# A new order of steps, written out, on the four engines of an eight-core attention and expert stack

### What is the reference?

```python
x = x + L0_xcond(ctx, layernorm(x), lens, pt, W_a, W_c)      # windowed attention, tanh
x = x + L0_ffn(layernorm(x), ...)    # 8 experts of 512, gelu, top 2 weigh them, layernorm behind
x = x + L1_xcond(layernorm(x), ctx, ctx, tau, delta, ...)    # 16 heads of 8
x = x + L1_ffn(layernorm(x), ...)    # 16 small gated experts and a shared one, silu
x = x + L2_xcond(layernorm(x), ctx, ctx, tau, delta, ...)
x = x + L2_ffn(layernorm(x), ...)    # 8 experts of 512, relu
x = x + L3_xcond(layernorm(x), ctx, ctx, tau, delta, ...)
x = x + L3_ffn(layernorm(x), ...)    # 8 experts of 512, gelu
# a head attention: softmax((q k^T * tau + delta) / sqrt(8)) v, then @ Wo^T + bo
# an expert layer:  sum_e comb[:, e] * (act(x @ W1[e] + b1[e]) @ W2[e] + b2[e])
```

### Which lines change?

The scheduler (`steps`, `plan`, `kept_warm`, the table of urgencies) is removed, and the program of each engine is written out as calls of the same functions, with the same waits, in another order. The loads and the functions themselves are unchanged. `exp_table()`, an activation that has no use but to have the exponential's table loaded, stood behind layer 0's last gelu and now stands inside layer 2. The calls of `warm` are 18 in place of 19. On each engine the order differs in many places; these are the stretches at the first attention and the gated layer, and one of the last layer:

```diff
-URGENCY = {('pool', 'experts_root', 0, 0): 4, ...}
-def plan(): ...
-def kept_warm(tensor, ended, todo): ...
 def build(nc, t, out):
-    order, _ = plan()
...
-            for name, *args in order["pool"]:
-                do[name](*args)
+            ...
+            key_bias(0)
+            weights(0, 1)
+            pair_keys(1)
+            pair_keys(2)
+            for n in range(3):
+                keys(0, n)
+            post_root(0)
+            heads_root(0, 0)
+            query_bias(1)
+            pair_queries(0)
+            pair_queries(1)
+            ...
-            for name, *args in order["scalar"]:
-                do[name](*args)
+            ...
+            for k in range(4):
+                gelu(0, 1, 7, k)
+            exp(0, 0, 0)
+            exp(0, 0, 1)
+            keys(1, 0)
+            keys(1, 1)
+            heads_front(0, 1)
+            queries(0, 1)
+            experts_front(1, 0)
+            ...
-            for name, *args in order["vector"]:
-                do[name](*args)
+            ...
+            inverse(0, 0)
+            divide(0, 0)
+            queries(0, 1)
+            project(0, 0)
+            experts_stats(1, 0)
+            values(1)
+            experts_apply(1, 0)
+            maxima(0, 1, 0)
+            maxima(0, 1, 1)
+            silu_step(0, 0)
+            up(0, 0)
+            shift(0, 1)
+            ...
-            for name, *args in order["tensor"]:
-                do[name](*args)
+            ...
+            for k in range(4):
+                out_expert(0, 1, 7, k)
+            scores(0, 0)
+            keys(1)
+            output(0, 0, 0)
+            den(0, 0, 0)
+            den(0, 0, 1)
+            heads_front(0, 1)
+            output(0, 0, 1)
+            queries(0, 1)
+            project(0, 0)
+            values(1)
+            maxima(0, 1)
+            warm(1)
+            experts_front(1, 0)
+            warm(1)
+            swish(0, 0)
+            logits(1, 0)
+            shift(0, 1)
+            swish(0, 1)
+            swish(0, 2)
+            scores(0, 1)
+            swish(0, 3)
+            swish(0, 4)
+            den(0, 1, 0)
+            den(0, 1, 1)
+            output(0, 1, 0)
+            weigh(0, 0)
+            output(0, 1, 1)
+            weigh(0, 1)
+            weigh(0, 2)
+            project(0, 1)
+            for n in range(3):
+                down(0, n)
+            experts_front(1, 1)
+            warm(2)
+            ...
+            logits(3, 0)
+            for k in range(4):
+                hidden(3, 0, 1, k)
+            out_expert(3, 0, 0, 0)
+            out_expert(3, 0, 0, 1)
+            for k in range(4):
+                hidden(3, 0, 2, k)
+            heads_front(2, 1)
+            ...
```

More of the change, by code:

```diff
@@ new lines, in _ @@
+            for k in range(4):
+                gelu(0, 0, 0, k)
+            gate(0, 0)
+            for k in range(4):
+                gelu(0, 0, 1, k)
+            for k in range(3):
+                gelu(0, 0, 2, k)
+            comb_turned(0, 0)
+            gelu(0, 0, 2, 3)
+            for k in range(4):
+                gelu(0, 0, 3, k)
+            keys(0, 0)
+            for k in range(4):
+                gelu(0, 0, 4, k)
+            experts_front(0, 1)
+            keys(0, 1)
+            for k in range(4):
+                gelu(0, 0, 5, k)
@@ new lines, in _ @@
+            gate(0, 1)
+            for k in range(4):
+                gelu(0, 0, 6, k)
+            for k in range(4):
+                gelu(0, 0, 7, k)
+            for k in range(4):
+                gelu(0, 1, 0, k)
+            for k in range(4):
+                gelu(0, 1, 1, k)
+            gelu(0, 1, 2, 0)
+            gelu(0, 1, 2, 1)
+            comb_turned(0, 1)
+            gelu(0, 1, 2, 2)
+            gelu(0, 1, 2, 3)
+            for k in range(4):
+                gelu(0, 1, 3, k)
@@ new lines, in _ @@
+            for k in range(4):
+                gelu(0, 1, 4, k)
+            heads_front(0, 0)
+            gelu(0, 1, 5, 0)
+            gelu(0, 1, 5, 1)
+            queries(0, 0)
+            gelu(0, 1, 5, 2)
+            gelu(0, 1, 5, 3)
+            for k in range(4):
+                gelu(0, 1, 6, k)
+            for k in range(4):
+                gelu(0, 1, 7, k)
+            exp(0, 0, 0)
+            exp(0, 0, 1)
+            keys(1, 0)
+            keys(1, 1)
+            heads_front(0, 1)
@@ new lines, in _ @@
+            for n in range(3):
+                spread_comb(1, n)
+            gates(1, 3)
+            gates(1, 4)
+            exp(1, 0, 0)
+            exp(1, 0, 1)
+            keys(2, 0)
+            keys(2, 1)
+            experts_front(2, 0)
+            for k in range(4):
+                gelu(2, 0, 0, k)
+            heads_front(1, 1)
+            gate(2, 0)
+            for k in range(4):
+                gelu(2, 0, 1, k)
+            queries(1, 1)
+            comb_turned(2, 0)
+            for k in range(4):
+                gelu(2, 0, 2, k)
@@ new lines, in _ @@
+            for k in range(4):
+                gelu(2, 0, 3, k)
+            gelu(2, 0, 4, 0)
+            exp(1, 1, 0)
+            exp(1, 1, 1)
+            for k in range(1, 4):
+                gelu(2, 0, 4, k)
+            for k in range(4):
+                gelu(2, 0, 5, k)
+            gelu(2, 0, 6, 0)
+            gelu(2, 0, 6, 1)
+            exp_table()
+            gelu(2, 0, 6, 2)
+            gelu(2, 0, 6, 3)
+            experts_front(2, 1)
+            for k in range(4):
+                gelu(2, 0, 7, k)
@@ new lines, in _ @@
+            gate(2, 1)
+            for k in range(4):
+                gelu(2, 1, 0, k)
+            for k in range(4):
+                gelu(2, 1, 1, k)
+            comb_turned(2, 1)
+            heads_front(2, 0)
+            queries(2, 0)
+            for k in range(4):
+                gelu(2, 1, 2, k)
+            for k in range(4):
+                gelu(2, 1, 3, k)
+            for k in range(4):
+                gelu(2, 1, 4, k)
+            exp(2, 0, 0)
+            exp(2, 0, 1)
+            for k in range(4):
+                gelu(2, 1, 5, k)
@@ new lines, in _ @@
+            for k in range(4):
+                gelu(2, 1, 6, k)
+            gelu(2, 1, 7, 0)
+            experts_front(3, 0)
+            for k in range(1, 4):
+                gelu(2, 1, 7, k)
+            gelu(3, 0, 0, 0)
+            gelu(3, 0, 1, 0)
+            gate(3, 0)
+            heads_front(2, 1)
+            queries(2, 1)
+            gelu(3, 0, 2, 0)
+            gelu(3, 0, 3, 0)
+            gelu(3, 0, 4, 0)
+            exp(2, 1, 0)
+            exp(2, 1, 1)
+            gelu(3, 0, 5, 0)
@@ new lines, in _ @@
+            window_align(1)
+            experts_apply(0, 0)
+            route(0, 0)
+            one_hot(0, 0)
+            window_add(1)
+            experts_stats(0, 1)
+            for k in range(3):
+                add_expert(0, 0, k)
+            experts_apply(0, 1)
+            b2(0, 0)
+            add_expert(0, 0, 3)
+            values(0)
+            route(0, 1)
+            add_expert(0, 0, 4)
+            one_hot(0, 1)
+            for k in range(5, 8):
+                add_expert(0, 0, k)
@@ new lines, in _ @@
+            post_stats(0)
+            add_expert(0, 1, 0)
+            post_scale(0)
+            post_apply(0)
+            heads_stats(0, 0)
+            add_expert(0, 1, 1)
+            heads_apply(0, 0)
+            add_expert(0, 1, 2)
+            b2(0, 1)
+            add_expert(0, 1, 3)
+            queries(0, 0)
+            add_expert(0, 1, 4)
+            maxima(0, 0, 0)
+            add_expert(0, 1, 5)
+            maxima(0, 0, 1)
+            add_expert(0, 1, 6)
+            shift(0, 0)
@@ new lines, in _ @@
+            heads_apply(1, 0)
+            silu_step(1, 0)
+            up(1, 0)
+            route(1, 1)
+            one_hot(1, 1)
+            queries(1, 0)
+            silu_step(1, 1)
+            up(1, 1)
+            silu_step(1, 2)
+            up(1, 2)
+            maxima(1, 0, 0)
+            maxima(1, 0, 1)
+            shift(1, 0)
+            silu_step(1, 3)
+            up(1, 3)
+            silu_step(1, 4)
+            up(1, 4)
+            weigh(1, 0)
+            weigh(1, 1)
+            inverse(1, 0)
@@ new lines, in _ @@
+            divide(1, 0)
+            project(1, 0)
+            experts_stats(2, 0)
+            weigh(1, 2)
+            experts_apply(2, 0)
+            down(1)
+            heads_stats(1, 1)
+            heads_apply(1, 1)
+            route(2, 0)
+            one_hot(2, 0)
+            queries(1, 1)
+            values(2)
+            add_expert(2, 0, 0)
+            maxima(1, 1, 0)
+            add_expert(2, 0, 1)
+            maxima(1, 1, 1)
+            shift(1, 1)
+            add_expert(2, 0, 2)
@@ new lines, in _ @@
+            b2(2, 0)
+            add_expert(2, 0, 3)
+            inverse(1, 1)
+            divide(1, 1)
+            add_expert(2, 0, 4)
+            project(1, 1)
```

(298 more changed lines are left out.)

633 lines of the change are left out of this document (236 added, 397 removed).

### What does the profiler show before the change?

The page is one execution under the profiler, slowest core; times in us unless marked ns, Lnnn a source line. Parts: engine busy times, 40 slices in busy tenths (PEclk is TensorE's granted clock), DMA queues, the critical chain, the costliest instruction groups (busy, mean ns, idle before and its releaser), DMA issues.

```text
span 170.9 us, 4859 instructions; the slowest of 8 cores (169.3 to 170.9 us)
## 1 busy us (share of the span) xinstructions
PE 162.0 (95%) x1846; PEld 150.1 (88%) x1846; DVE 86.3 (51%) x272; ACT 89.6 (52%) x243; POOL 41.6 (24%) x124
## 2 busy tenths in 40 slices
PE   7999999999999899897999999999999899999994
PEld 7797899899976788786789999989998899999993
DVE  3577232333647887678764725337352463351112
ACT  3367966556495147045446393574838426733321
POOL 8113740750006403150057001320000410013000
PEclk9999999999999999999999999999999999999999
DMA  5799999899919990000000000000000000000000
GB/s 131 186 266 318 349 287 337 320 303 394 330 50 315 303 361 13 2 4 0 4 0 4 0 4 0 0 6 0 4 0 2 4 0 4 0 4 15 0 4 15
DMA packets 4230, 18.52 MB, mean 108 GB/s; under 512 B 736, under 2 KB 2288, under 8 KB 3568
## 3 DMA queue, kind: packets, MB, share of 16 engines
q1 hardware_dynamic: 3920, 17.97, 32.5%
q10 hardware_dynamic: 288, 0.25, 0.6%
HBM read 18.09 MB, written 0.13 MB: 107 GB/s over the span
## 4 chain that ended last, share of the span: by engine, by line
PE 57%; issue 14%; DMA 9%; DVE 6%; SPq 5%; ACT 4%; POOL 3%; ACTq 0%; DVEq 0%; POOLq 0%
PE psH L1238 20%; PE psY L1238 19%; PE psS L1238 15%; DMA heads<-in_heads 9%; SPq L685 4%; ACT probs L922 2%; DVE m_pad L1118 1%; ACT hT L973 1%; PE psM L1238 1%; DVE gated_h L1211 1%; DVE gated_h L1203 1%; POOL rstd_experts L771 1%; PE psS L1317 1%; ACT L931 1%; DVE rden L1127 1%
## 5 line engine op out<-in xcount | busy, mean ns | idle before, releaser
L973 ACT ACTIVATE hT<-psH,small 128x128 f32<-128x128 f32 x128 | 36.2, 370 | 24.6 <-PE psH L1238 23.4
L1238 PE MATMUL psH<-xnT,moeA 128*128 128x128 f32 x256 | 33.4, 276 | 0.0
L1238 PE MATMUL psY<-moeA,hT 128*128 128x128 f32 x224 | 31.0, 280 | 0.3 <-ACT hT L973 0.3
L1238 PEld LDWEIGHTS psH<-xnT,moeA 128*128 128x128 f32 x256 | 30.9, 192 | 0.0
L1238 PEld LDWEIGHTS psY<-moeA,hT 128*128 128x128 f32 x224 | 27.4, 191 | 1.4 <-ACT hT L973 0.5
L1180 DVE SCALAR_TENSOR_TENSOR x<-psY,comb,x 128x128 f32<-128x128 f32 x28 | 9.8, 348 | 20.9 <-PE psY L1238 18.5
L1238 PE MATMUL psY<-moeB,hT 128*128 128x128 f32 x128 | 18.4, 283 | 0.2
L771 POOL TENSOR_TENSOR rstd_experts<-mv_experts,half 128x1 f32<-128x1 f32 x8 | 4.5, 561 | 57.3 <-DVE mv_experts L1022 57.2
L969 ACT ACTIVATE hT<-psH 128x512 f32<-128x512 f32 x16 | 9.6, 597 | 16.9 <-PE psH L1238 10.5
L1238 PE MATMUL psH<-xnT,moeB 128*128 128x128 f32 x128 | 17.2, 277 | 0.2 <-ACT hT L973 0.2
L1238 PEld LDWEIGHTS psY<-moeB,hT 128*128 128x128 f32 x128 | 15.8, 191 | 1.7 <-issue 0.9
(11 more groups left out here) (174 smaller groups left out, 240.0 us busy)
## 6 DMA issues: line engine op xcount, KB each, us to landing
moeB<-in_moe SPq DMA_DIRECT2D x1, 4096.0 KB, 16.6
moeA<-in_moe SPq DMA_DIRECT2D x1, 4096.0 KB, 16.4
moeA<-in_moe SPq DMA_DIRECT2D x4, 512.0 KB, 9.3
moeA<-in_moe SPq DMA_DIRECT2D x2, 1024.0 KB, 14.1
gated_w<-in_gated SPq DMA_DIRECT2D x1, 1920.0 KB, 21.0
heads<-in_heads SPq DMA_DIRECT2D x3, 516.0 KB, 16.2
heads<-in_heads SPq DMA_DIRECT2D x3, 256.0 KB, 15.6
first<-in_first SPq DMA_DIRECT2D x1, 192.0 KB, 4.1
```

What stands on the lines that cost most here:

```text
L973: last = act.activation(dst[:, cols], bank[:, cols], ACT.Relu if i == 2 else ACT.Gelu, bias=b1)
L1238: return pe.matmul(o, l, r, start=start, stop=stop)
```

### What were the times without the change?

| what | value |
|---|---|
| time, median of 3 | 172.32 us (172.3 to 172.38) |
| the profiled execution's span, slowest core | 170.9 us |
| TensorE busy | 162.0 us (95%), 1846 instructions |
| VectorE busy | 86.3 us (51%) |
| ScalarE busy | 89.6 us (52%) |
| GpSimd busy | 41.6 us (24%) |
| granted TensorE clock | 1.000 of full speed, 0.999 on one core |
| products of zeros (psH<-still) | 38 instructions, 8.1 us busy |
| TensorE busy in 50 to 65 us | 13.73 of 15 us |
| TensorE busy in 65 to 80 us | 13.56 of 15 us |
| TensorE busy in 100 to 120 and 140 to 160 us | 19.76 and 19.99 of 20 us |

### Did it help?

Change in run time: +6.5%.

The kernel after takes 183.49 us (median, 183.41 to 184.28) against 172.35 us, a ratio of 1.065 with a 95% interval of 1.063 to 1.067: 11 us slower. In what follows an experiment is given by its ratio to the kernel before, measured beside it, and "of 172.3" turns a ratio into microseconds. Times and ratios count only runs in which no die was held up as a whole; of the experiment that reorders the first attention these were two, so it has two times and no interval.

A forecast was written before the change was run, and what follows sets the result against it. The prediction took TensorE, busy 95% of the span, to fix most of the time, so a new order changes only its waits: 172.3 + 1.6 (late first attention) - 1.0 (given back) = 172.9 us, 171.2 to 174.5 in 8 of 10 cases.

The forecast's parts named there:

- The exponentials start about 1.0 us later, and TensorE has nothing to put in that wait: Layer 0's first attention: the last expert's second product (1.16 us) now stands ahead of the score product, delaying the exponentials.
- The second maxima product comes 1.8 us late: First attention: values(1), which this product needs, now stands behind project(0,0); estimated 1.8 us later than its 56.63.
- The dropped exp_table call: End of layer 0's last gelu: costs nothing, as the table load begins there, ahead of the scores' end.
- VectorE paces the gated layer, so 1.6 us of the delay arrive at its end: Gated layer, after the first attention: of the 1.8 us delay, 1.6 us was taken as loss in the sum.
- weights(0,1) of layer 0: Now ahead of two steps that wait for weights, so its 0.20 us wait goes; part of the 1.0 us given back.
- A wait costs its length: Not stated in the prediction; its sum adds and subtracts waits in microseconds and has no term for the clock.
- The start: Named as one of the places where TensorE's waits lie; the sum has no term for it.
- 1.0 us is given back in layers 0, 2 and 3: Gains: weights(0,1)'s 0.20 us wait, heads_front(2,1)'s 0.61 us wait, and 0.2 us from small gaps and one warm product less.
- both of the waits that were named: The 0.20 us wait of weights(0,1) and the 0.61 us wait of heads_front(2,1), both predicted to go.
- The other side: Gated layer absorbs the late attention, only 0.3 us arrives, give-backs stand: 171.6 us; chance of faster by over 0.2%: 0.34.

### Why was the prediction wrong?

The prediction was 172.9 us, 0.6 us slower, in a range up to 174.5; measured were 183.49 us, 11 us slower. The direction was right, the size off by far. The main cause is two calls on GpSimd: keys(1,2) and keys(1,3), which the score product of the second head attention, maxima(1,0), needs, stand behind a step that waits for a late gate, so TensorE waits 3.9 us and then runs at half clock. With these two calls alone put back the kernel took 177.49 us, so they are worth 6 of the 11 us; with them alone moved late in the kernel before it took 176.76 against 172.38 us. The rest are waits at the first attention and the start, on many cores again with the half clock behind them.

Point by point:

- *The exponentials start about 1.0 us later, and TensorE has nothing to put in that wait.* Right. Counted from the end of the last gelu they start 2.53 us later in place of 1.43, and TensorE idles 2.15 us for them.
- *The second maxima product comes 1.8 us late.* Right in mechanism and nearly in size on a core at full clock, where it is 1.4 us: the distance from the score product scores(0,0) to it is 9.31 us against 8.95, plus the 1.0 us of the expert product that moved ahead. On the slowest core it came 6.3 us late: 1.6 us had arisen in the start and 0.6 in layer 0 behind it, and keys(1), the denominators and outputs ran at 1.2 GHz. With the first attention's calls alone put back in the old order the kernel took 180.55 and 181.94 us.
- *The dropped exp_table call, which only had the exponential's table loaded, costs nothing.* Right: the table load of 1.28 us starts at 49.63 us, when the last gelu ends, and is over 1.2 us before the exponentials start.
- *VectorE paces the gated layer, so 1.6 us of the delay arrive at its end.* This is the step that failed. In the gated layer's second half GpSimd set the end of the wait: from experts_front(1,1), the start of that half, to the score product maxima(1,0) it is 8.51 us in place of 4.61. Of GpSimd's new order the prediction names one call, weights(0,1) of layer 0, for a gain of 0.2 us; the two key steps further down in the same list stand nowhere in its sum.
- *A wait costs its length.* Never said, but the whole sum was built on it: the clock is a term that it put at nothing. Before, the mean clock was 0.999 to 1.000 on every core, so no price of a low clock could be read from the trace; the only hint was that the kernel before puts products of zeros where it expects TensorE to idle. With all waits kept and three of them filled with such products the kernel took 1.038 times the time of before, not 1.065: 4.7 us of the loss were the clock.
- *The start.* The sum had nothing for it. Yet GpSimd's memsets of 2.73 us had moved from the first 4 us to where VectorE computes the second window's mask, and held it up, and the products of zeros had moved from the wait ahead of window_front(1) to places behind. The kernel with the memsets alone put first again took 181.87 us.
- *1.0 us is given back in layers 0, 2 and 3.* Near in size: 1.3 us less from experts_front(2,0), the start of layer 2's experts, to the end, and both of the waits that were named are gone. But the sum missed a new wait of 1.32 us for VectorE in the last layer, so where the rest of the gain comes from is open. And it is no net gain: with the two key steps, the memsets and the first attention's calls put back and products of zeros in the waits left, the kernel took 172.28 us, ratio 1.0006. In its trace the gated layer's first half still takes 15.7 us in place of 14.6, which eats most of what is given back.
- *The other side: the gated layer's chain absorbs most of the delay, 171.6 us.* It absorbed nothing; the distance across its first half, from the second maxima product to experts_front(1,1), grew by 1.1 us (15.67 in place of 14.59).

### What carries over to other kernels?

When a schedule is rewritten, take each engine's list in turn and ask of every step what it now stands behind, and what that one waits for: a step of an engine that is busy for 23% of the time held up the one that is busy for most of it. Move each consumer's last missing input first; the time between "could have run" and "runs", 28 us here, shows such a step at a glance. And price a new wait of TensorE above its length: here the 11.2 us were 6.5 us of waits and 4.7 us of lower clock, which products of zeros in the same waits gave back.

### What did the runs show of the hardware?

- A short wait of TensorE can bring the half clock, and the same wait needn't. Ahead of window_front(1), a product at 8 to 10 us, it idled 1.32 to 1.34 us on five cores of the kernel after; on four of them half clock followed at 10 to 11 us, on the fifth, core 2, only at 16 us, behind its 2.15 us wait. With the two GpSimd calls, the memsets and the first attention's calls put back, three cores idled 1.32 to 1.34 us there and kept the full clock, while three with 1.34 us and one with 1.17 us fell, and a core of the kernel before kept it behind 1.86 us. So no length of wait in these runs divides the cores that fall from those that don't. Within or behind the 3.88 to 3.90 us ahead of the score product maxima(1,0) all eight cores of the kernel after fell. With products of zeros in the waits all cores had a mean clock of 0.989 or more. Which cores fall changes from one execution to the next, and this spreads the times of such a kernel over 1 to 2 us.
- While GpSimd filled three tiles with zeros (0.95 us each, back to back), VectorE's tensor-scalar operations from SBUF to SBUF stood still: one took 2.67 us in place of 0.28, through all three fills, and on cores 0, 1 and 5 one took 1.86, 2.38 and 1.78 us. An operation with two tensor inputs between them wasn't held up: on core 1 it took its usual 0.34 us at 8.90 us, with the fills running from 8.85. The Trainium skill ("SBUF — State Buffer", section "SBUF: two separate sides") says that GpSimd shares a pair of ports with VectorE under an exclusive lock, against a VectorE operation in a two-port mode, or one with two SBUF inputs if GpSimd's operation reads SBUF, and that the one that starts first holds it for its whole instruction. The trace agrees, as the fills read nothing, with one remark: on six cores VectorE's operation stood still through two or three of the fills, not one of them.
- ScalarE's table load stands ahead of the wait of the exponential that needs it: it began at 49.63 us while the exponential waited for its scores until 52.14 us, so it cost nothing here.
